# Moving the preparation of cross attention into the last chunk of a recurrence, with W_q and W_k multiplied beforehand

## The diff under test

- Scores are (x W_q^T + b_q)(c W_k^T + b_k)^T. The kernel now forms W_qk = W_q^T W_k once, makes q' = x W_qk + W_k^T b_q, and takes the scores as q' c^T from the transposed context. What b_k adds is the same for all positions of a row; it goes into the row's maximum (`prod`, `qb`, `full`).
- The transposes of W_v and of the context, W_qk, the bias terms (`fold`) and the values are 18 steps of TensorE (`PE_PREP`), each copied out whole by ScalarE (`ACT_PREP`), in slots of the last chunk of the recurrence. They are plain float32 products. The context's load is issued one group of spreads earlier.
- At the start of the next block the context and the values are only split in high and low parts.
- The normalisation's moments, before taken for 12 tiles inside the last chunk and for 4 behind it, are taken for 2 tiles there, and then one tile in each `step`.
- The last 66 columns of the scores are two float32 products with `c_end` in place of six of split parts.

```diff
+PREPS = 18
+PE_PREP, ACT_PREP = [34 + 2 * n for n in range(PREPS)], [41 + 2 * n for n in range(PREPS)]
...
-                if n == KM * NQ - 2:
+                if n == KM * NQ - 3:
                     sp_.wait_ge(z_ps, KM * NQ)
                     sp_.wait_ge(br_ps, NG * NQ)
                     load_next(sp_)
...
                 if q == NQ - 1 and k == DVE_NEXT:
                     dve.wait_ge(x1_done, NT - CHT)
-                    for i in range(NT - CHT):
-                        dve.bn_stats(next_stats[:, i, :], x_res[:, i, :])
+                    for i in range(2):
+                        last = dve.bn_stats(next_stats[:, i, :], x_res[:, i, :])
+                    link(last)
+                    for i in range(2):
+                        last = dve.bn_aggr(next_mv[:, i, :], next_stats[:, i, :])
+                    last.then_inc(next_moments, 1)
...
+            def prepare(n):                       # TensorE, at PE_PREP[n]; ScalarE copies out at ACT_PREP[n]
+                if n == 0:
+                    pe.wait_ge(x1_done, CHT * (NQ - 1))
+                    pe.wait_ge(w_here, 48)
+                if n >= 2:
+                    pe.wait_ge(prep_done, n - 1)
+                out = psF[:, n % 2, :]
+                if n == 0:
...
+                elif n < QK:
...
+                    for c in range(a // P, b // P):
+                        last = pe.transpose(out[:, c * P - a:(c + 1) * P - a], c_raw[:, c, k * P:(k + 1) * P], ident[:, :])
+                elif n == QK:
+                    for k in range(KE):
+                        for a in range(KE):
+                            last = pe.matmul(out[:, k * DM:(k + 1) * DM], w_raw[:, 0, a, k * P:(k + 1) * P], w_raw[:, 1, a, :],
+                                             start=(a == 0), stop=(a == KE - 1))
+                elif n == FOLD:
...
+                else:
...
+                    a = 2 * (n - V_FIRST)
+                    for c in range(a, min(a + 2, KC)):
+                        for k in range(KE):
+                            last = pe.matmul(out[:, (c - a) * DM:(c - a + 1) * DM], c_all[:, k, c * P:(c + 1) * P], wvT[:, k, :],
+                                             start=(k == 0), stop=(k == KE - 1))
+                last.then_inc(prep_ps, 1)
...
                 if q == NQ - 1 and k == PE_LAST:
                     pe.wait_ge(x1_done, CHT * q)
+                    pe.wait_ge(prep_done, PREPS)
                     pe.wait_ge(gated, KM * q + KM - 1)
...
                     for m in range(KE):
-                        act.activation(q_hi[:, (i + 1) % 2, m, :], psA[:, (KE + m) * P:(KE + m + 1) * P], ACT.Identity,
-                                       bias=bq[:, m:m + 1]).then_inc(qhi_ready, 1)
+                        last = act.activation(q[:, (i + 1) % 2, m, :], psA[:, (KE + m) * P:(KE + m + 1) * P], ACT.Identity,
+                                              bias=fold[:, DM + 1 + m:DM + 2 + m])
+                    last.then_inc(q_ready, 1)
+                    act.wait_ge(q_ready, i + 2)
+                    act.activation(q_hi[:, (i + 1) % 2, :, :], q[:, (i + 1) % 2, :, :], ACT.Copy).then_inc(qhi_ready, 1)
...
+            def context_high(g):
+                a, b = KCOL[g]
+                act.activation(c_hi[:, :, a:b], c_all[:, :, a:b], ACT.Copy).then_inc(chi_ready, 1)
+
+            context_high(0)
+            step(-1)
+            for g in range(1, NGRP):
+                context_high(g)
+            for a, b in GRP:
+                act.activation(v_hi[:, a:b, :], v_all[:, a:b, :], ACT.Copy).then_inc(vhi_ready, 1)
             for i in range(NT + 2):
                 step(i)
...
+            def moments(t):
+                dve.bn_stats(stats2[:, t % 2, :], x_res[:, t, :]).then_inc(dve_link, 1)
+                dve.wait_ge(dve_link, 2 * t - 3)
+                dve.bn_aggr(mv[:, t, :], stats2[:, t % 2, :]).then_inc(mv2, 1)
...
                         dve.copy_predicated(sc[:, par, a:b], mask_sb[:, par, a:b], psS[:, a:b]).then_inc(masked, 1)
+                    dve.wait_ge(xn2_ready, i + 1)
+                    dve.scalar_tensor_tensor(prod[:, :], xn2[:, par, :], 1.0, fold[:, 0:DM + 1], ALU.mult, ALU.mult,
+                                             accum_out=qb[:, :]).then_inc(qb_ready, 1)
                     dve.wait_ge(masked, 2 * i + 2)
                     dve.reduce_max(mx[:, par:par + 1], sc[:, par, :], AXX).then_inc(dve_link, 1)
-                    dve.wait_ge(dve_link, i + 2)
-                    dve.tensor_scalar(nb[:, par:par + 1], mx[:, par:par + 1], -SCALE, None, ALU.mult).then_inc(nb_ready, 1)
+                    dve.wait_ge(qb_ready, i + 1)
+                    dve.wait_ge(dve_link, i + 1 + min(i + 1, NT - 2))
+                    dve.tensor_tensor(full[:, :], mx[:, par:par + 1], qb[:, :], ALU.add).then_inc(full_ready, 1)
+                    dve.wait_ge(full_ready, i + 1)
+                    dve.tensor_scalar(nb[:, par:par + 1], qb[:, :], full[:, 0:1], SCALE, ALU.subtract, ALU.mult).then_inc(nb_ready, 1)
...
+            step(-2)
+            context_low(0)
+            step(-1)
+            for g in range(1, NGRP):
+                context_low(g)
+            for g, (a, b) in enumerate(GRP):
+                dve.wait_ge(vhi_ready, g + 1)
+                dve.tensor_tensor(v_lo[:, a:b, :], v_all[:, a:b, :], v_hi[:, a:b, :].bitcast(F32), ALU.subtract).then_inc(vlo_ready, 1)
             for i in range(NT + 2):
                 step(i)
...
                         for k in range(KE):
-                            last = products(psS[:, a:b], (q_hi[:, i % 2, k, :], q_lo[:, i % 2, k, :]),
-                                            (k_hi[:, k, a:b], k_lo[:, k, a:b]), k == 0, k == KE - 1)
+                            if s == len(SCOL) - 1:
+                                last = pe.matmul(psS[:, a:b], q[:, i % 2, k, :], c_end[:, k, :], start=(k == 0), stop=(k == KE - 1))
+                            else:
+                                last = products(psS[:, a:b], (q_hi[:, i % 2, k, :], q_lo[:, i % 2, k, :]),
+                                                (c_hi[:, k, a:b], c_lo[:, k, a:b]), k == 0, k == KE - 1)
```

More of the change, by code:

```diff
@@ L117, in sem @@
             return ctx.enter_context(nc.semaphore(name))
-        w_in, xnT, xn, xp, xs = shared
+        w_in, xnT, xn, xp, xs, conv_d, b_rep0, xc0, zs0 = shared
+        next_mv, next_rstd, c_raw, w_raw, bq, bk, c_all, v_all, wqk, wvT, fold, w_here, c_here, b_here = following
+        next_stats = sb("next_stats", [P, 2, 6])
         w_x = sb("w_x", [P, KM, 2 * NS])
@@ L138, in scan_block @@
         hlast = sb("hlast", [P, TILES])
[L139 to L140 removed]
+        zs = (zs0, sb("zs1", [P, KM, CH]))
+        xc = (xc0, sb("xc1", [P, KM, CH]))
         dt_u = sb("dt_u", [P, NDT, 2, CH])
         rep = sb("rep", [P, 2, QC, 2, CH])
[L143 removed]
+        b_rep = (b_rep0, sb("b_rep1", [P, NG, CH]))
         b_in = sb("b_in", [P, NB, CH])
@@ L172, in scan_block @@
         proj_ps, x1_done = sem("proj_ps"), sem("x1_done")
+        next_moments, next_pow, prep_ps, prep_done = sem("next_moments"), sem("next_pow"), sem("prep_ps"), sem("prep_done")
+        C_COLS = [(k, a, min(a + BANK, SKP)) for a in range(0, SKP, BANK) for k in range(KE)]
+        C_FIRST, QK, FOLD, V_FIRST = 1, 1 + len(C_COLS), 2 + len(C_COLS), 3 + len(C_COLS)
         rep_pool = sem("rep_pool")
@@ L278, in _ @@
                         pool.wait_ge(dt_ready, i + 1)
-                        pool.tensor_tensor(u[:, i % NDT, :], dt[:, i % NDT, :], xc[:, c % 2, i % KM, :], ALU.mult).then_inc(u_ready, 1)
+                        pool.tensor_tensor(u[:, i % NDT, :], dt[:, i % NDT, :], xc[c % 2][:, i % KM, :], ALU.mult).then_inc(u_ready, 1)
+            pool.wait_ge(next_moments, 1)
+            pool.tensor_tensor(next_rstd[:, 0:2], next_mv[:, 0:2, 1], eps[:, 0:2], ALU.add).then_inc(next_pow, 1)
+            pool.wait_ge(next_pow, 1)
+            pool.tensor_tensor(next_rstd[:, 0:2], next_rstd[:, 0:2], power[:, 0:2], ALU.pow)
         @block.scalar
@@ L352, in front @@
                     evac_b(q, ACT_BR.index(k))
+            def prepare(n):
+                if n == 0:
+                    act.wait_ge(proj_ps, CHT * (NQ - 1))
+                    act.wait_ge(b_ready, TILES * (NQ - 1))
+                act.wait_ge(prep_ps, n + 1)
+                src = psF[:, n % 2, :]
+                if n == 0:
+                    dst = wvT[:, :, :].rearrange("p k n -> p (k n)")
+                elif n < QK:
+                    k, a, b = C_COLS[n - C_FIRST]
+                    src, dst = src[:, 0:b - a], c_all[:, k, a:b]
+                elif n == QK:
+                    dst = wqk[:, :, :].rearrange("p k n -> p (k n)")
+                elif n == FOLD:
+                    src, dst = src[:, 0:1 + DM + KE], fold[:, 0:1 + DM + KE]
+                else:
+                    a = 2 * (n - V_FIRST)
+                    b = min(a + 2, KC)
```

(134 more changed lines are left out.)

130 lines of the change are left out of this document (36 added, 94 removed).

## The computation

```python
x = x + _L0_attn_ref(_layernorm(x), ...)          # recurrence: 512 channels x 16 states over 2048 steps
# cross attention, on _layernorm(x) and ctx
q = jnp.einsum('bse,ae->bsa', query, Wq) + bq
k = jnp.einsum('bse,ae->bsa', key, Wk) + bk       # key = value = ctx
v = jnp.einsum('bse,ae->bsa', value, Wv) + bv
scores = jnp.einsum('bqa,bka->bqk', q, k) / 16
scores = jnp.where(mask == 0, -1e10, scores)      # a mask on the context's positions
attn = jax.nn.softmax(scores, axis=-1)
x = x + jnp.einsum('bqk,bka->bqa', attn, v)
x = x + _L0_ffn_ref(_layernorm(x), ...)           # router, 16 experts, shared convolution
```

## The kernel as it stood

| what | value |
|---|---|
| time, median of 3 runs | 802.74 us (801.52 to 804.01) |
| time of the profiled execution | 803.74 us |
| its span | 802.0 us |
| mean granted TensorE clock | 0.881 |
| busy over the span: PE, DVE, ACT, POOL | 80%, 75%, 53%, 57% |
| 340 to 360 us (last chunk): PE, DVE, ACT busy of 20; granted clock | 8.88, 20.00, 11.34; 0.62 |
| 360 to 380 us (last chunk): the same | 7.81, 20.00, 9.04; 0.50 |
| 380 to 400 us (last chunk): the same | 12.59, 20.00, 11.07; 0.60 |
| 400 to 420 us: the same | 18.22, 15.85, 7.62; 1.00 |
| 460 to 480 us (query tiles): the same | 20.00, 12.26, 8.61; 1.00 |

### Its profile

How to read it: one execution, slowest core, us unless ns; L and a number is a source line. 1 busy time by engine, 2 the same in 40 slices (tenths; PEclk the granted TensorE clock), 3 DMA queues, 4 the chain that set the end, 5 groups by cost and what they waited for, 6 DMA issues and landing times. The chain is left out here.

```text
span 802.0 us, 10752 instructions
## 1 busy us (share of the span) xinstructions
PE 643.1 (80%) x3196; PEld 404.6 (50%) x3196; DVE 598.8 (75%) x1009; ACT 421.8 (53%) x744; POOL 455.9 (57%) x328
## 2 busy tenths in 40 slices
PE   4689758997599854744698899999999988899950
PEld 2133213341134210300278799989988964588840
DVE  5786889799999999999974666778597754344316
ACT  2577897687987797554543234343433320244420
POOL 3178789799998999997712122121333346045550
PEclk9799986999699975755699899999999999999985
DMA  7184134444333535763020213331331149555408
GB/s 199 27 185 104 34 73 105 105 105 106 72 90 74 132 70 117 197 147 72 2 88 2 71 52 136 108 122 59 130 98 66 60 134 333 114 153 154 134 23 306
DMA packets 58294, 87.39 MB, mean 109 GB/s; under 512 B 14101, under 2 KB 43224, under 8 KB 58238
## 3 DMA queue, kind: packets, MB, share of 16 engines
q1 hardware_dynamic: 42686, 67.24, 32.6%
q10 hardware_dynamic: 11616, 10.76, 4.2%
q0 software_dynamic: 3936, 8.72, 3.2%
HBM read 36.54 MB, written 18.66 MB: 69 GB/s over the span
## 5 line engine op out<-in xcount | busy, mean ns | idle before, releaser
L271 POOL TENSOR_TENSOR b_in<-rep,b_rep 128x1024 f32<-128x1024 f32 x128 | 299.0, 2356 | 38.3 <-DVE h L482 31.4
L482 DVE TENSOR_TENSOR_SCAN h<-ps,hlast,b_in 128x512 f32<-128x512 f32 x256 | 306.2, 1267 | 14.2 <-ACT ps L388 7.7
L388 ACT ACTIVATE ps<-rep,neg_a 128x512 f32<-128x512 f32 x256 | 171.4, 685 | 62.3 <-DVE h L482 58.7
L620 PE MATMUL ps<-h,pick 128*32 128x512 f32 x512 | 86.8, 757 | 63.3 <-DVE h L482 63.0
L922 POOL DMA_INDIRECT rows_by_token<-yt,yrow x46 | 44.7, 972 | 55.3 <-DVE yrow L1259 28.1
L620 PEld LDWEIGHTS ps<-h,pick 128*32 128x32 f32 x512 | 11.1, 119 | 127.0 <-DVE h L482 117.1
L517 PE MATMUL ps<-xnT,w_in 128*128 128x512 f32 x128 | 67.2, 671 | 8.8 <-ACT xnT L317 3.2
L1066 DVE TENSOR_TENSOR p_lo<-ps,p_hi 128x512 fp32r<-128x512 f32 x64 | 35.1, 587 | 43.0 <-ACT p_hi L933 42.8
L1297 PE MATMUL ps<-v_hi,p_hi 128*128 128x256 f32 x208 | 59.7, 287 | 1.2 <-DVE x_res L1163 1.2
L1297 PE MATMUL ps<-v_lo,p_hi 128*128 128x256 f32 x208 | 58.5, 281 | 0.0
L1297 PE MATMUL ps<-v_hi,p_lo 128*128 128x256 f32 x208 | 58.5, 281 | 0.0
(11 more groups left out here) (229 smaller groups left out, 1300.3 us busy)
## 6 DMA issues: line engine op xcount, KB each, us to landing
rep<-dt_u SPq DMA_DIRECT2D x252, 128.0 KB, 2.4
mask_sb<-in_mask_BxSxS_ik_dram SPq DMA_DIRECT2D x16, 800.5 KB, 4.4
xt<-rows_by_expert SPq DMA_DIRECT2D x46, 129.0 KB
rows_by_token<-pad ACTq DMA_DIRECT2D x4, 1024.0 KB, 5.1
yb<-rows_by_token SPq DMA_DIRECT2D x4, 512.0 KB, 4.5
yb<-rows_by_token ACTq DMA_DIRECT2D x4, 512.0 KB, 5.7
x_res<-in_x_dram SPq DMA_DIRECT2D x1, 1536.0 KB, 8.7
c_raw<-in_ctx_dram SPq DMA_DIRECT2D x1, 1536.0 KB
```

Source lines behind the costliest of these rows:

```text
L271: pool.tensor_tensor(b_in[:, (t - 1) % NB:(t - 1) % NB + 2, :], u_rep[:, n % 2, j - 1:j + 1, :], b_rep[:, q % 2, g, :].unsqueeze(1).to_bro ...
L388: act.activation(psA[:, t % NDA, :], dt_rep[:, n % 2, j, :], ACT.Exp, scale=neg_a[:, k:k + 1]).then_inc(exp_ready, 1)
L482: dve.tensor_tensor_scan(h[:, QC * (s % NH) + j, :], psA[:, t % NDA, :], b_in[:, t % NB, :], hlast[:, k:k + 1], ALU.mult, ALU.add).then_in ...
L620: last = pe.matmul(psY[32 * j:32 * j + 32, :], pick[:, :], h[:, QC * (s % NH) + j, :], start=False, stop=(g == NG - 1))
```

## Forecast, written ahead of the run

VectorE's scans were taken to bind before the boundary, a serial preparation chain behind it, then TensorE. The sum was 802.7 - 20 - 3.4 + 3 = 782 us, expected between 774 and 792 us; faster 0.92, slower 0.05.

## On the chip

Change in run time: -2.2%.

| | time, median | ratio to before, 95% interval | span of the profiled execution | granted clock |
|---|---|---|---|---|
| before | 802.55 us | | 802.0 us | 0.881 |
| after | 785.38 us (785.14 to 786.08) | 0.9783 (0.9767 to 0.9799) | 783.6 us | 0.897 |

What follows compares the result with a forecast made beforehand.

Steps and rivals of the forecast that it cites:

- Start of attention: From block boundary to first exponential: splits 9.0 us, first query about 4, first tile about 6; with waits 19 us, 20 less.
- Moments out of the scans: In the recurrence, ten moments leave VectorE's path between scans, 10 x 0.34 us, so 3.4 us less.
- TensorE falling behind in the last chunk: Some 35 us of new TensorE work in 18 slots over about 45 us; falls behind a little, 3 us more.
- so this is hidden: In each query tile, about 0.5 us of new VectorE work before the exponential fits in 0.7 us before TensorE needs it.
- The narrower last scores: In the query tiles, they give back about 0.1 us a tile, 1.5 us; a slower clock at first costs about as much.

## Afterwards

### Why the prediction was right, and where a step was off

**The main cause.** The work that prepares cross attention stood between the recurrence and the first query tile, and now runs on TensorE and ScalarE while VectorE's scans bind the last chunk. From the block boundary to the end of the first exponential the time fell from 39.1 to 18.8 us, 20.3 us less, where the whole kernel won 17.2 us. With the same new steps run behind the scans instead of between them, the kernel took 805.6 us, 20.2 us more than the changed kernel and 3.0 us more than the one before. The multiplied weights remove the key projection and its splits, but the remaining steps took 21.1 us in series, so they gain only by being hidden. Hidden they cost nothing: with them between the scans the last chunk took 78.7 us from its first scan's start to its last one's, with them taken out 78.8 us. Whether the old projections would have fitted between the scans as well was not tested.

**Start of attention: right.** The prediction took 20 us off, from about 9 us of splitting on VectorE, a first query, and a first tile. The stretch measured 18.8 us where 19 us had been estimated, and the splits 8.6 us (c_lo and c_end 4.2 us, v_lo 4.4 us by their own durations). The estimate left something out: with the values' split moved behind the first tile only 1.3 us of its 4.4 us were won, as TensorE's scores, partly at its lower clock, end just behind it.

**Moments out of the scans: right.** The prediction took off 3.4 us for the statistics of ten tiles that leave the last chunk. From the start of its first scan to the start of its last that chunk took 81.6 us before and 78.7 us after, 3.0 us less; two aggregations, 0.3 us, are new in it. With the moments of twelve tiles put back, aggregations included, it took 82.6 us.

**TensorE falling behind in the last chunk: this step failed, the cost of 3 us did not come.** The prediction put the 64 new instructions of 256 columns at 410 ns each, 26 us, and all the new work at some 35 us, more than the gaps between the scans could quite hold. They took 16.1 us (12.3 for the values, 2.8 for the weights, 1.0 for the bias), and all the preparation kept TensorE busy for 23.4 us. The price was misread: the row behind it has 32 instructions with 8.1 us of busy time and a mean length of 410 ns, and neighbours overlap, so one costs 8.1 / 32 = 0.253 us. 64 of them then make 16.2 us, which is what came. A slow clock was not the reason, as 24 of those 32 ran at a granted clock of 1.00 (5.45 us from 333.14 us on, 0.227 us each). The scans show no wait. That the boundary came only 1.95 us earlier, and not 3, is a start that lay 0.6 us later before the first scan and some 0.5 us more in the three chunks that the change doesn't touch.

**Query tiles: "so this is hidden" failed.** The prediction set about 0.5 us of new work on VectorE against 0.7 us between the end of the exponential and the transposes that need it, and took the tiles as unchanged. The work was sized rightly: from the masking's start to the exponential's it is 4.60 us in place of 4.08 us, 0.52 us more (the product adds 0.19 us, the added sum and its hand-overs 0.33 us). The slack was misread. The 0.7 us ends where the product ahead of the transposes ends, but the first transposition had started before that, 0.54 us behind the exponential; and the hand-over alone takes 0.05 us where TensorE waits. So 0.49 us were free, and eight transposes take 1.09 us from start to end when TensorE has waited for them, in place of 1.04 us: 12.17 - 0.49 + 0.52 + 0.05 = 12.25 us, and a regular tile measured 12.27 us. With the product taken one step earlier 0.19 us left that way, and the period fell to 12.08 us. The narrower last scores shortened TensorE's part (3.17 us of scores in place of 3.34 us in a regular tile), but TensorE no longer bound, so the 1.5 us that the prediction gave back for them were not collected.

In all the tiles lost 2.6 us, where the prediction had 0, and 2.2 us of it lie in two of the 15 periods, which the prediction didn't look at: 12.73 to 13.86 us and 13.10 to 14.18 us. There the router's work follows on VectorE, and the chain of waits ran through it before as well, so little of what was added there could hide. The 1.13 us of the first are 0.68 us between the maximum and the router's work (0.53 us of them the moments), 0.18 us of the product, and 0.29 us of a small conversion on VectorE that is held up while GpSimd works (1.81 us in place of 1.52 us). With the moments out of these tiles the two periods measured 13.24 and 13.59 us. The held conversion matters most: in the same step of a later group of tiles, where in the changed kernel it took 0.17 us, the period was 12.26 us with all the new work in it (12.75 us before, where it was held for 1.53 us there too). This is a comparison within the traces; no run moved the conversion.

**What is not explained.** From the start of the last exponential on the changed kernel took 1.3 us longer. Six kernels whose code is the same there took between 161.6 and 165.0 us for it, so this difference can't be put down to the change.

The sum of the prediction was 782 us, and the kernel measured 785.4 us. By the two profiled executions the terms that differ are the 2.6 us of the tiles and these 1.3 us; the recurrence gave 1.95 us where 0.4 us had been left of it (3.4 less 3), partly by an error that fell the right way, the cost that did not come.

### What to carry to other kernels

Work on an engine that is half idle costs nothing when its results are not needed soon: look for it just ahead of a boundary where that engine becomes the bound, and price it by the busy time of a group over its count, not by the mean length of one, as neighbours overlap. An identity that removes products is worth its time only where those products are on the path; here, put in series, it was worth nothing. Slack must be read from the start of the instruction that waits, not from the end of the one ahead of it, and less the hand-over. Look at the irregular steps apart: there may be no slack there, and another engine may hold up a small instruction.

### What the runs showed of the hardware

**A short conversion held for the length of a GpSimd fill.** VectorE's conversion of 128 x 8 elements took 1.81 us in one of its four places in the kernel after and 0.17 to 0.19 us in the others. In the slow one GpSimd was in an addition and then a fill of 1601 columns; the conversion ends 0.03 us behind the fill. In the kernel before two of the four were held in the same way, for 1.52 and 1.53 us. Timelines of VectorE and of GpSimd, kernel after:

```profile
516.14 1.81 DVE L1153 CAST at_f<-top_at 128x8 f32<-128x8 uint32 x1
...
570.26 0.17 DVE L1153 CAST at_f<-top_at 128x8 f32<-128x8 uint32 x1
```

```profile
515.82 0.72 POOL L961 TENSOR_TENSOR x_res<-x_res,bv 128x256 f32<-128x256 f32 x1
516.49 1.43 POOL L963 MEMSET sc<- 128x1601 f32 x1
```

The Trainium skill, "SBUF — State Buffer", section "Who interferes with whom", has a rule for this: a cast can take the pair of ports that VectorE shares with GpSimd, and whichever came first keeps it for its whole instruction. By that rule the trace agrees in part: 1.81 us against 0.17 us, with the end at the fill's end. But the fill started at 516.49 us, 0.35 us behind the conversion, and still went first. No run here moved the fill, so this is read from the trace and not tested.

**The clock of TensorE, in both directions.** With the preparation in the slots the mean granted clock of the three slices of the last chunk rose from 0.50 to 0.62 up to 0.82 to 0.91; with it taken out of the slots again it was 0.59 to 0.67. At the start of attention, where TensorE was busy for 1.6 of 4 us from 407 to 411 us, it then got 0.53 from 411 to 418 us, and its products of 512 columns started 0.43 us apart in place of 0.23 us. The Trainium skill, "TensorE: Matmul & The Clock Gate", section "Wait — 56ns, not 53.3ns?", puts such starts at 426.7 ns and 215.7 ns in the two states; the trace agrees with the first (0.43 us) and lies a little above the second (0.23 us).
